# Graph attention on an 8192-node graph: diagonal groups visited inside row 0

### What is the reference?

```python
mean, var = H.mean(0), H.var(0)
Hn = (H - mean) * rsqrt(var + 1e-5) * gamma + beta
Hx = Hn @ Wt + bt                        # 8192 x 128
e = sigmoid(Hx @ Hx.T)                   # symmetric, 8192 x 8192
Am = where(ceil(A * 0.01) > 0, e, -9e15)
Am = Am.at[idx, idx].set(1.0)            # the diagonal
Aw = softmax(Am, axis=1)
out1 = leaky_relu(Hn @ W1 + b1)          # 64 columns
out2 = leaky_relu(Aw @ (Hn @ W2 + b2))   # 64 columns
x = layernorm(x + concatenate([out1, out2], -1))
```

### What does the change do?

The list of visits is now (0,0), then (0,j) and (j,j) in turn for j = 1 to 15, then the remaining 105 pairs. `xt` has its own buffer, and the two halves of Hx are written over it, group by group. The projection of group i happens at one place of each four units of row 0 (`projected`), in two of the three score banks. GpSimd sets the diagonal in the adjacency ahead of its transposes, and a matmul with a large multiple of the identity drives the diagonal scores to saturation. tanh writes straight into `f_b`, and exp works in place. The sums of a diagonal group j > 0 go to `acc_j` together with those of the pair (0,j).

```diff
+    VISITS = [(0, 0)]
+    for j in range(1, NG):
+        VISITS += [(0, j), (j, j)]
+    VISITS += [(i, j) for i in range(1, NG) for j in range(i + 1, NG)]
...
+    def projected(k):
+        i = k // 4 + 2
+        return i if k >= 0 and k % 4 == 0 and i < NG else None
...
-        xt = ring[:, 1:3, :, :, :].rearrange("p s h b n -> p (s h b n)")
+        xt = sb("xt", [P, N], F32)
+        hx = xt[:, :].bitcast(F16)
...
 # sync: loads
+            for v, (gi, gj) in enumerate(VISITS):
+                s = v % RING
+                if v >= RING:
+                    sp.wait_ge(adjt_ready, UT * (v - RING) + UT)
...
 # gpsimd
+            def set_diagonal(v):
+                pool.wait_ge(adj_loaded[v % RING][0], 16 * loads_of(v, 0))
+                for b in range(GB):
+                    blk = ring[:, v % RING, 0, b, b * P:(b + 1) * P]
+                    nc.gpsimd.affine_select(out=blk, in_=blk, compare_op=ALU.not_equal, fill=1.0, base=0,
...
-            for b in range(NLAST):
-                pool.wait_ge(last_step, LAST_STEPS - NLAST * GB)
-                w = slice(b * GB, (b + 1) * GB)
-                tt(var_l[:, w], var_l[:, w], half[:, :], ALU.pow).then_inc(last_rstd, 1)
+            pool.wait_ge(last_step, LAST_STEPS - NLB)
+            tt(var_l[:, :], var_l[:, :], half[:, :], ALU.pow).then_inc(last_rstd, 1)
...
 # scalar
+            def upper_hx(i):
                 act.wait_ge(hx_ready, i + 1)
+                act.wait_ge(og_ready, i + 1)
...
+                nc.scalar.activation(hx[:, 2 * i * GW:(2 * i + 1) * GW], hx_bank[i][:, :], ACT.Identity, bias=bts
                                      ).then_inc(hi_made, 1)
...
             for k in range(U + 1):
+                i = projected(k - 1)
+                if i is not None:
+                    upper_hx(i)
                 if is_off(k - 1):
                     copy_out(k - 1)
...
 # vector
+            def lower_hx(i):
                 dve.wait_ge(hi_made, i + 1)
+                stt(out=hx[:, (2 * i + 1) * GW:(2 * i + 2) * GW], in0=hx_bank[i][:, :], scalar=bts,
+                    in1=hx[:, 2 * i * GW:(2 * i + 1) * GW], op0=ALU.add, op1=ALU.subtract).then_inc(lo_made, 1)
...
+            for k in range(U + 1):
+                i = projected(k - 1)
+                if i is not None:
+                    lower_hx(i)
                 if k + 1 < U:
                     split(k + 1)
-                i = (k + 5) // 2
-                if k % 2 and i < NG:
-                    project(i)
-                if k < DIAG + 1 and k >= UT and k % UT == 0:
-                    flush_diagonal(k // UT - 1)
+                if i is not None:
+                    bias_g(i)
                 if k - 1 in ROW_END:
                     flush_row(ROW_END[k - 1], k - 1)
                 if k < U:
                     mask_i(k)
                 if is_off(k):
                     mask_j(k)
...
+                if i is not None:
                     lower_g(i)
-                if is_off(k - 1) and (k - 1) % UT == UT - 1:
-                    flush_pair((k - 1 - DIAG) // UT)
+                if k - 1 in COL_END:
+                    flush_column(COL_END[k - 1], k - 1)
...
 # tensor
             for k in range(U + 1):
                 if is_off(k - 1):
                     transpose_p(k - 1)
                 if k + LAG < U:
                     make_scores(k + LAG)
                 if is_off(k - 1):
                     product_j(k - 1)
-                if 0 < k <= DIAG:
-                    product_i(k - 1)
                 if k + 1 < U:
                     transpose_adj(k + 1)
-                if is_off(k):
+                if k < U:
                     product_i(k)
-                i = (k + 6) // 2
-                if k % 2 == 0 and i < NG:
-                    project(i)
+                i = projected(k)
+                if i is not None:
+                    project_hx(i)
+                    project_g(i)
```

More of the change, by code:

```diff
@@ L34, in gnn_kernel @@
     UT = 2
[L35 to L38, removed]
+    VISITS = [(0, 0)]
+    for j in range(1, NG):
+        VISITS += [(0, j), (j, j)]
+    VISITS += [(i, j) for i in range(1, NG) for j in range(i + 1, NG)]
+    NV = len(VISITS)
+    U = NV * UT
     AC = DH + 1
@@ L45, in gnn_kernel @@
     ON_POOL = 13
+    NLB = (NG - ON_POOL) * GB
+    BIG = 64.0 * HS * HS
     adj_rows = adj.rearrange("(b p) n -> p b n", p=P)
@@ L51, in groups @@
     def groups(u):
-        if u < DIAG:
-            return u // UT, u // UT, u % UT
-        return *PAIRS[(u - DIAG) // UT], u % UT
+        return *VISITS[u // UT], u % UT
     def is_off(u):
[L58 to L64, removed]
+        return 0 <= u < U and VISITS[u // UT][0] != VISITS[u // UT][1]
+    OFF = [0]
+    for u in range(U):
+        OFF.append(OFF[-1] + is_off(u))
+    ROW_END = {UT * v + UT - 1: i for v, (i, j) in enumerate(VISITS) if i != j and j == NG - 1}
+    COL_END = {}
+    for v, (i, j) in enumerate(VISITS):
+        if i != j:
+            COL_END[UT * (v + (i == 0)) + UT - 1] = v
+    def projected(k):
+        i = k // 4 + 2
+        return i if k >= 0 and k % 4 == 0 and i < NG else None
     ctx = ExitStack()
@@ L90, in gnn_kernel @@
         p_t = sb("p_t", [P, 2, UW], F32)
-        hx_f = p_j[:, 0, :].rearrange("p (s n) -> p s n", s=2)
-        og = p_j[:, 1, :].rearrange("p (s b n) -> p s b n", s=2, b=GB)
-        leak = p_t[:, 0, 0:2 * GB * DH].rearrange("p (s b n) -> p s b n", s=2, b=GB)
+        og = sb("og", [P, GB, 2 * DH], F32)
+        leak = sb("leak", [P, 2, GB, DH], F32)
         ident_bf = sb("ident_bf", [P, P], BF16)
         ident_f = sb("ident_f", [P, P], F32)
+        big_bf = sb("big_bf", [P, P], BF16)
         wt = sb("wt", [P, D], F32)
@@ L106, in gnn_kernel @@
         gam, bet, btc, bts, bn_a, bn_b, exp_bias = (cols[:, i:i + 1] for i in range(7))
-        half = sb("half", [P, GB], F32)
+        half = sb("half", [P, NLB], F32)
         minus_one = sb("minus_one", [P, GB], F32)
@@ L125, in gnn_kernel @@
         bank = [sc[0], sc[1], sc[2], pt_ps[0]]
-        g_ps = acc_j
+        hx_bank = {0: pt_ps[0], 1: pt_ps[1]}
+        g_bank = {0: acc_i, 1: acc_j}
         par_loaded = sem("par_loaded")
@@ L158, in gnn_kernel, with loads_of @@
         LAST_STEPS = 6 + 3 * NLB
-        def loads_of(p, h):
-            n = sum(slot(q) == slot(p) for q in range(p + 1))
-            return n + (NG // 2 if slot(p) == 0 else 0)
+        def loads_of(v, h):
+            return sum(w % RING == v % RING and (h == 0 or is_off(UT * w)) for w in range(v + 1))
         flush_no = {}
-        for k in range(U + 2):
-            if k < DIAG + 1 and k >= UT and k % UT == 0:
-                flush_no[("d", k // UT - 1)] = len(flush_no)
+        for k in range(U + 1):
             if k - 1 in ROW_END:
                 flush_no[("i", ROW_END[k - 1])] = len(flush_no)
-            if is_off(k - 1) and (k - 1) % UT == UT - 1:
-                flush_no[("j", (k - 1 - DIAG) // UT)] = len(flush_no)
+            if k - 1 in COL_END:
+                flush_no[("j", COL_END[k - 1])] = len(flush_no)
         def row_complete(i):
-            return flush_no[("i", i)] + 1 if i < NG - 1 else flush_no[("j", NP - 1)] + 1
+            return flush_no[("i", i)] + 1 if i < NG - 1 else flush_no[("j", NV - 1)] + 1
+        sc_order = [("s", u, h) for u in range(LAG) for h in range(2)]
+        for k in range(U):
+            if k + LAG < U:
+                sc_order += [("s", k + LAG, h) for h in range(2)]
+            if projected(k) is not None:
+                sc_order += [("h", projected(k)), ("g", projected(k))]
+        sc_no = {key: q for q, key in enumerate(sc_order)}
+        for i in range(2, NG):
+            hx_bank[i] = sc[sc_no[("h", i)] % NSC]
+            g_bank[i] = sc[sc_no[("g", i)] % NSC]
         @block.sync
@@ L183, in _ @@
                 sp.dma_start(res[:, i * XQ:(i + 1) * XQ, :], x_rows[:, i * XQ:(i + 1) * XQ, :]).then_inc(x_loaded[i], 16)
[L184 to L201, removed]
+            for v, (gi, gj) in enumerate(VISITS):
+                s = v % RING
+                if v >= RING:
+                    sp.wait_ge(adjt_ready, UT * (v - RING) + UT)
                 sp.dma_start(ring[:, s, 0, :, :], adj_rows[:, gi * GB:(gi + 1) * GB, gj * GW:(gj + 1) * GW]
                              ).then_inc(adj_loaded[s][0], 16)
[L204 to L207, removed]
+                if gi == gj:
+                    continue
+                if v >= RING and OFF[UT * (v - RING + 1)]:
+                    sp.wait_ge(masked_j, OFF[UT * (v - RING + 1)])
                 sp.dma_start(ring[:, s, 1, :, :], adj_rows[:, gj * GB:(gj + 1) * GB, gi * GW:(gi + 1) * GW]
@@ L228, in _ @@
             pool.wait_ge(const_made, 9)
+            ts(big_bf[:, :], ident_f[:, :], BIG, None, ALU.mult).then_inc(const_made, 1)
             pool.wait_ge(bn_step, 2)
@@ L234, in first_half @@
                 pool.wait_ge(og_made, i + 1)
-                h1 = og[:, i % 2, :, 0:DH]
+                h1 = og[:, :, 0:DH]
```

(214 more changed lines are left out.)

27 lines of the change are left out of this document (4 added, 23 removed).

### What did one profiled run look like?

How to read it: one execution, slowest core, us unless ns; L and a number is a source line. 1 busy time by engine, 2 the same in 40 slices (tenths; PEclk the granted TensorE clock), 3 DMA queues, 4 the chain that set the end, 5 groups by cost and what they waited for, 6 DMA issues and landing times.

```text
span 1213.6 us, 42252 instructions
## 1 busy us (share of the span) xinstructions
PE 1121.5 (92%) x18244; PEld 908.6 (75%) x18244; DVE 1063.2 (88%) x1051; ACT 930.9 (77%) x1361; POOL 478.6 (39%) x496
## 2 busy tenths in 40 slices
PE   5777747999999999999999999999999999999993
PEld 4454525888888888888888888888888888888882
DVE  4677747999999999999999999999999999999996
ACT  3766636888888888888888888888888888888881
POOL 0766632000180037007105405408135273666896
PEclk9999979999999999999999999999999999999997
DMA  7233354888888888888888888888888888888861
GB/s 214 71 105 105 105 206 134 255 260 257 251 269 261 249 268 259 252 270 249 262 266 250 263 264 252 266 258 257 266 255 269 257 261 258 270 249 267 268 186 36
DMA packets 147417, 279.74 MB, mean 230 GB/s; under 512 B 5472, under 2 KB 15328, under 8 KB 147232
## 3 DMA queue, kind: packets, MB, share of 16 engines
q1 hardware_dynamic: 145040, 273.43, 74.9%
q0 software_dynamic: 1040, 3.41, 0.7%
q10 hardware_dynamic: 1152, 0.20, 0.1%
HBM read 272.83 MB, written 4.19 MB: 228 GB/s over the span
## 4 chain that ended last, share of the span: by engine, by line
PE 81%; DVE 1%; issue 0%; POOL 0%; POOLq 0%; ACTq 0%; ACT 0%; DVEq 0%
PE pt_ps L652 18%; PE adj_t L617 9%; PE sc L596 8%; PE sc L597 8%; PE sc L595 8%; PE acc_i L624 5%; PE acc_j L624 5%; PE acc_i L625 5%; PE acc_j L625 5%; PE acc_i L623 5%; PE acc_j L623 5%; DVE p_i L451 0%; DVE res L551 0%; DVE f_b L540 0%; POOL f_b L312 0%
## 5 line engine op out<-in xcount | busy, mean ns | idle before, releaser
L444 DVE TENSOR_TENSOR f_b<-f_b 128x1024 f16<-128x1024 f32 x272 | 395.9, 1455 | 2.4 <-ACT f_b L358 2.4
L369 ACT COPY p_t<-pt_ps 128x512 f32<-128x512 f32 x480 | 257.7, 589 | 153.3 <-PE pt_ps L652 153.3
L348 ACT ACTIVATE tanh_b<-sc 128x512 f32<-128x512 f32 x544 | 324.6, 597 | 53.9 <-PE sc L597 37.9
L451 DVE SCALAR_TENSOR_TENSOR p_i<-adj_t,f_b 128x1024 f32<-128x1024 bf16 x272 | 330.0, 1213 | 0.0
L358 ACT ACTIVATE f_b<-tanh_b,cols 128x1024 f32<-128x1024 f32 x272 | 313.6, 1153 | 8.9
L467 DVE SCALAR_TENSOR_TENSOR p_j<-ring,f_b 128x1024 f32<-128x1024 f32 x240 | 296.4, 1235 | 0.0
L652 PE MATMUL pt_ps<-ident_f,p_j 128*128 128x128 f32 x1920 | 256.6, 277 | 0.0
L281 POOL TENSOR_TENSOR rden<-acc_s,minus_one 128x4 f32<-128x4 f32 x13 | 14.8, 1135 | 596.5 <-DVE acc_s L483 596.5
L624 PE MATMUL acc_i<-g,p_i 128*128 128x64 f16 x2176 | 229.0, 195 | 0.0
L623 PE MATMUL acc_i<-g,p_i 128*128 128x65 f16 x2176 | 228.5, 193 | 0.0
L625 PE MATMUL acc_i<-g,p_i 128*128 128x65 f16 x2176 | 227.8, 193 | 0.0
(11 more groups left out here) (86 smaller groups left out, 1550.7 us busy)
## 6 DMA issues: line engine op xcount, KB each, us to landing
ring<-in_adj_dram SPq DMA_DIRECT2D x256, 1024.0 KB, 5.5
res<-in_x_dram SPq DMA_DIRECT2D x8, 512.0 KB, 7.5
out_dram<-res POOLq DMA_DIRECT2D x13, 256.0 KB, 4.5
out_dram<-res SPq DMA_DIRECT2D x1, 768.0 KB, 4.1
wt<-in_L_gnn_Wt_dram ACTq DMA_DIRECT2D x1, 64.0 KB, 5.9
w<-in_L_gnn_W_dram ACTq DMA_DIRECT2D x2, 32.0 KB, 6.2
b<-in_L_gnn_b_dram ACTq DMA_DIRECT2D x2, 32.0 KB, 6.4
cols<-in_L_gnn_gamma_dram ACTq DMA_DIRECT2D x1, 0.5 KB, 2.8
```

What stands on the lines that cost most here:

```text
L348: nc.scalar.activation(tanh_b[:, u % 2, h * GW:(h + 1) * GW], sc[(2 * u + h) % NSC][:, :], ACT.Tanh, scale=0.5 / (HS * HS)).then_inc(tanh_ ...
L444: tt(f.bitcast(F16)[:, 0::2], f, f.bitcast(BF16)[:, 1::2], ALU.subtract).then_inc(split_done, 1)
L451: stt(out=p_i[:, u % 2, :], in0=adj_t[:, :], scalar=0.0, in1=f_b[:, u % NF, :], op0=ALU.is_gt, op1=ALU.mult).then_inc(masked_i, 1)
```

### How long did it take before?

| what | value |
|---|---|
| median of 3 runs | 1215.43 us (1214.15 to 1215.56) |
| the profiled execution's own time | 1215.72 us |
| its span | 1213.6 us |
| TensorE busy, share of the span | 1121.5 us, 92% |
| VectorE busy | 1063.2 us, 88% |
| ScalarE busy | 930.9 us, 77% |
| GpSimd busy | 478.6 us, 39% |
| 62 to 158 us (diagonal groups): TensorE, VectorE busy of 96.00 us | 69.42 us, 73.78 us |
| 166 to 180 us: TensorE busy of 14.00 us | 0.00 us |
| 300 to 600 us (pairs): TensorE, VectorE busy of 300.00 us | 300.00 us, 278.83 us |

### Did it help?

The kernel now needs 0.78% more time.

The changed kernel takes 1224.76 us (median of 4, 1224.49 to 1225.03) against 1215.49 us for the kernel before beside it: ratio 1.0078, 95% interval 1.0063 to 1.0093, so 9.3 us slower. The profiled span is 1222.7 us against 1213.6 us.

What follows compares the result with a forecast made beforehand. Pairs bound by TensorE, so all hung on row 0: 14 cycles of 19.5 us from about 37 us, then some 25 us, start row 1 about 6 us late; with the end's saving about 1219 us. Predicted 1218 us, range 1195 to 1236.

Steps and rivals of the forecast that it cites:

- The load that waits for the last projection and the diagonal set between mask and product go away: Diagonal stage ahead of the pairs: the change removes a load's wait of 15.5 us and the diagonal set.
- The pairs after row 0 cost the same, 4.12 us a unit: The 105 pairs after row 0, bound by TensorE, still cost 866 us; the end some 19 us, less about 0.8.
- VectorE meets `lower_hx` ahead of its next split and loses some 4 us there: Row 0: VectorE waits for TensorE (about 6.0 us) and ScalarE's copy (0.7) with 2.7 us to do; some 4 idle.
- VectorE's own work is 15.5 us a cycle: Row 0: VectorE's work about 15.5 us a cycle, splits of 1.4 to 1.65, masks 1.2, `lower_hx` 0.69.
- 19.5 us a cycle: Row 0: a cycle of two diagonal units, two pair units and one projection takes 19.5 us, 14 from about 37 us.
- Row 1 starts near 335 us: End of row 0: after 14 cycles and some 25 us without projections, row 1 starts near 335 us.
- About 6 us late: Start of row 1: about 6 us after the 329 us until which row 0 may last without loss.
- The other side: row 0 at TensorE's pace, 15 to 16 us a cycle, about 1165 us: Row 0: VectorE's wait overlaps, a cycle takes 15 to 16 us, kernel about 1165 us; chance of faster 0.38.

### Why was the prediction right in direction, and where its sum was off?

The main cause of the 9.3 us is the place of the projection in VectorE's list in row 0, the stretch in which diagonal groups and pairs now alternate. VectorE goes through its list in order; `lower_hx`, which makes the low half of Hx and needs a projection on TensorE and a copy on ScalarE, stands there ahead of a split and a mask that need neither. In a cycle of row 0 VectorE waits 5.9 us at that place, and TensorE then waits 2.15 us for the mask. With nothing changed but VectorE's order (split and mask ahead of the projection's steps, and the low half of g one unit later) the kernel took 1181.1 us instead of 1224.76, and a cycle 17.02 us instead of 20.26. That is 34 us faster than the kernel before: what the change takes away is real, and the waits that this order makes gave it back with 9 us on top. Both moves were needed: with the split and the mask put ahead alone, VectorE stood at the low half of g instead, and the kernel took 1244.12 us.

Part of it comes through TensorE's clock. With VectorE's order as in the change, and 18 unused matmuls in TensorE's wait, the granted clock of row 0 (60 to 280 us) was 1.00 instead of 0.92, and the kernel took 1211.35 us, 13.4 us less. So the half clock behind the wait is worth more than the whole of the 9.3 us by which the change lost; it is not a second cause, since it goes with the wait.

Point by point:

- "The load that waits for the last projection and the diagonal set between mask and product go away": right. TensorE's single wait of 15.5 us is gone.
- "The pairs after row 0 cost the same, 4.12 us a unit": right, 4.12 us. The end gave back 0.65 us, where 0.8 was said.
- "VectorE meets `lower_hx` ahead of its next split and loses some 4 us there": the mechanism was right, and the size too small. The wait was 5.9 us, and 4.9 us with the clock held up. The chain was reckoned from VectorE's last `mask_j` with TensorE at full clock and ready for it; in the trace TensorE comes to those transposes 1.4 us late (178.52 against about 177.1 us), since it has just run some 3 us at half clock. With the wait filled and the clock at 1.00 it came 0.35 us late (172.42 against 170.85 + 1.22).
- "VectorE's own work is 15.5 us a cycle": too high. It was busy 14.4 us (56.79 of 80 us, times 20.26 / 80), because its splits took 1.38 us and not up to 1.65.
- "19.5 us a cycle": measured 20.26. This is the term that was mis-sized: from the first to the last `lower_hx` 263.5 us passed, where 13 x 19.5 = 253.5 were reckoned. The two errors above nearly cancel at full clock (19.26 us, measured with the wait filled); what was left out is the clock. The prediction had no term for it, although the trace before had shown the clock at 0.57 in the stretch in which TensorE stood idle (busy us of TensorE first, the clock third from the right):

```profile
166.00:180.00 14.00, 0.00 (x0) 0.00 (x0) 2.46 (x3) 1.07 (x2) 4.44 (x6) 0.57 1.03 382
```

- "Row 1 starts near 335 us": it started at 342.4 us. Beside the 10 us of the cycles, the first `lower_hx` came 3 us later than the sum had it (43.9 against 37 + 4), and from the last one to row 1 it took 35.0 us, where 15.5 + 25 were allowed.
- "About 6 us late": 9.7 us late, and that the forecast came out on the slower side is in part luck. It took the first pair's transposes to begin at 204.9 us, but they began at 208.9, the first row read and not one unit before it. So row 1 had started at 332.7 us and not at 329, and 335 would have been 2.3 us late; and the end behind the last pair took 15.3 us (35.94 less 5 units of 4.12), not 19. With that row read rightly the same sum gives about 1215.5 us, 2 us above the span of the kernel before: hardly a change. The misreading added nearly 4 us, in the direction in which the cycle was too short.
- "The other side: row 0 at TensorE's pace, 15 to 16 us a cycle, about 1165 us": it did not happen in this order. With the order mended the cycle came to 17.02 us and the time to 1181.1 us. A wait of 2.1 us in front of `lower_hx` remains in VectorE's list there.

The Trainium skill, in TensorE: Matmul & The Clock Gate, section "HAM oscillation — how this bites in real kernels", tells of a kernel in which TensorE waits some 3 to 5 us for a DMA between bursts of matmuls, and every burst starts at half rate. The trace agrees in part: the waits here are shorter, 0.91 and 2.15 us, and the clock was at 0.50 for a stretch behind them in 12 of the 14 cycles, while in the other two the same waits left it at 1.00. With the wait filled by unused matmuls it stayed at 1.00 in all of them.

### What carries over to other kernels?

When two stages are woven together, write down for each engine what stands at the head of its list while another engine's result is on the way, and what behind it could already run; move that ahead, and then look for the next place where it stands, for with one of two such places mended this kernel was 19 us slower than with none. A wait of TensorE inside an otherwise full stretch can cost, beside its own length, a stretch at half clock behind it (here about 1 us in a cycle of 20), so read the granted clock of the stage before you sum its work at full rate. A few unused matmuls in the wait tell, in one run, how much of a loss is the clock.

### What did the hardware show that was not expected?

The clock fell to half in a stage in which TensorE was busy 85% of the time (67.68 of 80 us), after one wait of 0.91 us and one of 2.15 us with 0.9 us of scores between them; behind the same two waits it stayed at 1.00 in two of the 14 cycles of row 0. In the diagonal stage of the kernel before TensorE was busy 72% (69.42 of 96 us), with no wait for a mask over 1.7 us, and was granted 1.00. So the busy share of a stage did not tell its clock here; in the run with the longer wait filled by unused matmuls the wait of 0.92 us was still there, and the clock stayed at 1.00.

VectorE's split is not of one length: 1.65 us on average in the diagonal stage of the kernel before, where GpSimd was busy 59.28 of 96 us, and 1.38 us in row 0 after, where GpSimd was busy 57.67 of 220 us. GpSimd's share alone does not order it: with the split and the mask put ahead alone, GpSimd was busy 46.05 of 220 us (60 to 280 us in both) and the split took 1.49 us. What makes the difference was not tested.
